# Cross-attention with a sorted mixture of experts: narrower sorted rows, and a new order of routes and tile list in the tail

### What does this kernel compute?

```python
# x: (8, 256, 256), context: (8, 77, 192); 16 heads, 8 experts
x = x + attention(layernorm(x), context) @ Wo + bo
xt = layernorm(x).reshape(tokens, 256)          # (x - m) / sqrt(v + 1e-5)
logits = xt @ router_w + router_b               # 8 experts
probs = softmax(logits)
gate, idx = max(probs), argmax(probs)           # top-1
x = x + gate * (xt @ expert_w[idx] + expert_b[idx])
```

### What does the change do?

A sorted row no longer carries the 256 values of the residual. It carries all 256 normed features, the standard deviation and the mean, and ScalarE rebuilds the residual of a tile as `xn * std + mean` into `ys` before VectorE adds the gated expert output. A row goes from 515 to 261 floats. As the normed features of a row sum to zero, one of them can be replaced by a one that multiplies the bias: before it was the last feature, now it is the first, so the weights have their first row taken from the others and the bias stands in their last row, by DMA at load time. The residual stays in `x_sb`. In the tail the route of batch E-1 comes before the residual of L, the rank and rows of E-1 before the route of E, and the list of tiles before the route of L; the first dense accumulations follow all of this.

```diff
-    X2, GATE, TOKEN, ROW = DM, 2 * DM, 2 * DM + 1, 2 * DM + 2
-    ONE = DM - 1
+    FEAT, ONE, STD, MEAN, GATE, TOKEN, ROW = 1, DM, DM + 1, DM + 2, DM + 3, DM + 4, DM + 5
...
-        TAIL = [("x2T", E - 1, 0), ("oT", L, 0), ("oT", L, 1), ("wo", E, 0), ("aT", L, 0), ("warm", 2, 0), ("wo", L, 0),
-                ("lg", E - 1, 0), ("warm", 5, 0), ("x2T", E, 0), ("warm", 2, 0), ("x2T", L, 0), ("lg", E, 0),
-                ("lg", L, 0), ("rank", E - 1, 0), *dense(0, 1), ("rank", E, 0), *dense(1, 6), *tiles(0, ST),
-                *dense(6, U)]
+        TAIL = [("x2T", E - 1, 0), ("oT", L, 0), ("oT", L, 1), ("wo", E, 0), ("aT", L, 0), ("lg", E - 1, 0),
+                ("wo", L, 0), ("warm", 4, 0), ("rank", E - 1, 0), ("warm", 4, 0), ("x2T", E, 0), ("x2T", L, 0),
+                ("lg", E, 0), ("lg", L, 0), ("rank", E, 0), *dense(0, 6), *tiles(0, ST), *dense(6, U)]
...
+                if k in group_of:
+                    pool.wait_ge(S["rstd2"], k + 1)
+                    g.tensor_tensor(xrow[:, k, :, STD], mv2[:, k, :, 1], rstd2[:, k, :], ALU.mult).then_inc(S["std"], 1)
...
-                    g.tensor_scalar(xrow[:, k, i, 0:ONE], xrow[:, k, i, X2:X2 + ONE], mv2[:, k, i, 0:1],
-                                    rstd2[:, k, i:i + 1], ALU.add, ALU.mult).then_inc(S["xn2"], 1)
+                    g.tensor_scalar(xrow[:, k, i, 0:DM], x_sb[:, k, i], mv2[:, k, i, 0:1], rstd2[:, k, i:i + 1],
+                                    ALU.subtract, ALU.mult).then_inc(S["xn2"], 1)
...
+            def rest_of_tile(n):
+
+                act.wait_ge(s_xs[n % RING], 16 * (n // RING + 1))
+                if n >= RING:
+                    act.wait_ge(s_put[n % RING], 16 * (n // RING))
+                a.activation(ys[n % RING][:], xs[n % RING][:, 0:DM], ACT.Identity, bias=xs[n % RING][:, MEAN:MEAN + 1],
+                             scale=xs[n % RING][:, STD:STD + 1]).then_inc(S["rest"], 1)
...
-                if n >= RING:
-                    dve.wait_ge(s_put[n % RING], 16 * (n // RING))
                 dve.wait_ge(S["y"], n + 1)
+                dve.wait_ge(S["rest"], n + 1)
                 v.scalar_tensor_tensor(out=ys[n % RING][:], in0=bank_of["tile", n, 0][:, 0:DM],
-                                       scalar=xs[n % RING][:, GATE:GATE + 1], in1=xs[n % RING][:, X2:X2 + DM],
+                                       scalar=xs[n % RING][:, GATE:GATE + 1], in1=ys[n % RING][:],
                                        op0=ALU.mult, op1=ALU.add).then_inc(S["y_sb"], 1)
...
             divide(L)
             residual(E)
+            route(E - 1)
             residual(L)
             norm2(E)
             norm2(L)
-            for b in range(E - 1, B):
-                route(b)
-            for b in range(E - 1, L):
-                ranked(b)
-                gates(b)
-                rows(b)
+            ranked(E - 1)
+            gates(E - 1)
+            rows(E - 1)
+            route(E)
+            ranked(E)
+            gates(E)
+            rows(E)
+            tile_list(NG - 1)
+            route(L)
             gates(L)
             shares(L)
             for kind, n, i in TAIL:
                 if kind == "dense":
-                    if n == 2:
-                        tile_list(NG - 1)
                     take_dense(n)
```

More of the change, by code:

```diff
@@ L115, in xattn_moe_kernel @@
         bo_sb = sb("bo_sb", [P, DM])
-        wr_last = sb("wr_last", [P, NE])
-        we_last = sb("we_last", [P, NE, DM])
+        wr_first = sb("wr_first", [P, NE])
+        we_first = sb("we_first", [P, NE, DM])
         ctx_sb = sb("ctx_sb", [SK, B, DC])
@@ L177, in xattn_moe_kernel @@
         xsT = [sb(f"xsT{n}", [P, DM]) for n in range(2)]
-        names = ("idle cleared zeroed ident masks parity slots pick vaug_set wq wk wv bk bq bv wo bo router we wr_less wr_b we_less we_b bqs bkp bvb "
+        names = ("std rest idle cleared zeroed ident masks parity slots pick vaug_set wq wk wv bk bq bv wo bo router we wr_less we_less bqs bkp bvb "
                  "ctxT ctxT_sb kT kz_act kz_dve xT xT_sb q q_sb "
@@ L289, in _ @@
                 sp.dma_start(x_sb[:, b], x_v[b]).then_inc(s_xload[b], 16)
-            sp.dma_start(wr_sb[:], router_w.rearrange("(c p) n -> p c n", p=P)).then_inc(S["router"], 16)
-            sp.dma_start(wr_last[:], router_w[ONE:DM].broadcast_to([P, NE])).then_inc(S["router"], 16)
+            sp.dma_start(wr_sb[:, 0], router_w[FEAT:FEAT + P]).then_inc(S["router"], 16)
+            sp.dma_start(wr_sb[0:P - 1, 1], router_w[FEAT + P:DM]).then_inc(S["router"], 16)
+            sp.dma_start(wr_sb[P - 1:P, 1], router_b.unsqueeze(0)).then_inc(S["router"], 16)
+            sp.dma_start(wr_first[:], router_w[0:FEAT].broadcast_to([P, NE])).then_inc(S["router"], 16)
             for e in range(NE):
-                sp.dma_start(we_sb[:, :, e], expert_w[e].rearrange("(c p) n -> p c n", p=P)).then_inc(S["we"], 16)
-                sp.dma_start(we_last[:, e], expert_w[e, ONE:DM].broadcast_to([P, DM])).then_inc(S["we"], 16)
+                sp.dma_start(we_sb[:, 0, e], expert_w[e, FEAT:FEAT + P]).then_inc(S["we"], 16)
+                sp.dma_start(we_sb[0:P - 1, 1, e], expert_w[e, FEAT + P:DM]).then_inc(S["we"], 16)
+                sp.dma_start(we_first[:, e], expert_w[e, 0:FEAT].broadcast_to([P, DM])).then_inc(S["we"], 16)
+            sp.dma_start(we_sb[P - 1:P, 1], expert_b.unsqueeze(0)).then_inc(S["we"], 16)
             sp.wait_ge(S["zeros"], 1)
@@ L312, in _ @@
                 sp.wait_ge(S["acc"], NE * (i + 1))
-                sp.dma_start(out_v[L][:, i], xrow[:, L, i, X2:X2 + DM]).then_inc(S["out"], 16)
+                sp.dma_start(out_v[L][:, i], x_sb[:, L, i]).then_inc(S["out"], 16)
             sp.wait_ge(S["out"], 16 * T)
@@ L409, in scatter @@
                 pool.wait_ge(S["xn2"], T * (b + 1))
+                pool.wait_ge(S["std"], b + 1)
                 if b == 0:
@@ L418, in scatter, with less_first @@
                                          xrow[:, b, t % T], None).then_inc(s_scattered[group_of[b]], 16)
-            def less_last(e):
+            def less_first(e):
                 if e == 0:
-                    pool.wait_ge(S["we"], 16 * 2 * NE)
-                g.tensor_tensor(we_sb[:, :, e], we_sb[:, :, e], we_last[:, e].unsqueeze(1).broadcast_to([P, C, DM]),
+                    pool.wait_ge(S["we"], 16 * (3 * NE + 1))
+                g.tensor_tensor(we_sb[:, 0, e], we_sb[:, 0, e], we_first[:, e], ALU.subtract).then_inc(S["we_less"], 1)
+                g.tensor_tensor(we_sb[0:P - 1, 1, e], we_sb[0:P - 1, 1, e], we_first[0:P - 1, e],
                                 ALU.subtract).then_inc(S["we_less"], 1)
@@ L451, in _ @@
                 if step == 0:
-                    pool.wait_ge(S["router"], 32)
-                    g.tensor_tensor(wr_sb[:], wr_sb[:], wr_last[:].unsqueeze(1).broadcast_to([P, C, NE]),
+                    pool.wait_ge(S["router"], 64)
+                    g.tensor_tensor(wr_sb[:, 0], wr_sb[:, 0], wr_first[:], ALU.subtract).then_inc(S["wr_less"], 1)
+                    g.tensor_tensor(wr_sb[0:P - 1, 1], wr_sb[0:P - 1, 1], wr_first[0:P - 1],
                                     ALU.subtract).then_inc(S["wr_less"], 1)
@@ L456, in _ @@
                     if 0 <= e < NE:
-                        less_last(e)
+                        less_first(e)
                 for b in SCATTERS.get(step, ()):
@@ L577, in _ @@
                     a.copy(bv_bc[:], bv_sb[:].unsqueeze(2).broadcast_to([P, C, P])).then_inc(S["bvb"], 1)
[L578 to L583, removed]
             for kind, n, c in TAIL:
@@ L590, in _ @@
                     take_aT(n)
-                elif kind == "lg" and n == L:
-                    for b in range(E - 1, B):
-                        exp_logits(b)
+                elif kind == "lg":
+                    exp_logits(n)
                 elif kind == "tile":
@@ L596, in _ @@
                         take_xsT(0)
+                    rest_of_tile(n)
                     if n + 1 < ST:
@@ L611, in moments @@
                 dve.wait_ge(S["ag" + n], T * (b + 1))
-            def to_norm(b, mv_, n):
-                v.tensor_scalar(mv_[:, b, :, 1], mv_[:, b, :, 1], EPS, None, ALU.add)
-                v.tensor_scalar(mv_[:, b, :, 0], mv_[:, b, :, 0], -1.0, None, ALU.mult).then_inc(S["var" + n], 1)
             def first_moments(b):
@@ L620, in first_moments @@
                 moments(b, x_sb[:, b], stats, mv, "1")
-                to_norm(b, mv, "1")
+                v.tensor_scalar(mv[:, b, :, 1], mv[:, b, :, 1], EPS, None, ALU.add)
+                v.tensor_scalar(mv[:, b, :, 0], mv[:, b, :, 0], -1.0, None, ALU.mult).then_inc(S["var1"], 1)
             def norm2(b):
@@ L627, in norm2 @@
                 for i in range(T):
-                    v.tensor_scalar(xrow[:, b, i, 0:ONE], xrow[:, b, i, X2:X2 + ONE], mv2[:, b, i, 0:1],
-                                    rstd2[:, b, i:i + 1], ALU.add, ALU.mult).then_inc(S["xn2"], 1)
```

(19 more changed lines are left out.)

### What does the profiler show before the change?

How to read it: one execution, slowest core, us unless ns; L and a number is a source line. 1 busy time by engine, 2 the same in 40 slices (tenths; PEclk the granted TensorE clock), 3 DMA queues, 4 the chain that set the end, 5 groups by cost and what they waited for, 6 DMA issues and landing times.

```text
span 190.0 us, 4522 instructions
## 1 busy us (share of the span) xinstructions
PE 172.7 (91%) x1533; PEld 119.1 (63%) x1533; DVE 112.7 (59%) x409; ACT 80.5 (42%) x176; POOL 89.0 (47%) x129
## 2 busy tenths in 40 slices
PE   7889888999999999999999999998999089978993
PEld 2566665776876876777776676475743068756650
DVE  0394965348688768928738768147789713433433
ACT  2353356666646646646655646730300022322300
POOL 7446361500950934994870722702043005777771
PEclk9999999999999999999999999999999957999999
DMA  5999999999999961102030110200014377689800
GB/s 146 248 327 337 307 409 377 368 403 393 388 380 396 388 235 64 58 3 111 0 116 0 55 62 3 111 3 0 0 61 162 77 232 226 192 265 300 283 13 28
DMA packets 17319, 35.75 MB, mean 188 GB/s; under 512 B 3047, under 2 KB 8015, under 8 KB 17297
## 3 DMA queue, kind: packets, MB, share of 16 engines
q1 hardware_dynamic: 14320, 29.27, 45.4%
q0 software_dynamic: 2128, 5.53, 7.7%
q10 hardware_dynamic: 850, 0.68, 1.3%
HBM read 12.31 MB, written 24.07 MB: 191 GB/s over the span
## 4 chain that ended last, share of the span: by engine, by line
PE 66%; DMA 12%; DVE 9%; issue 4%; POOL 4%; ACT 3%; SPq 2%; ACTq 0%; DVEq 0%; POOLq 0%
PE s_ps L962 9%; PE bank L1012 8%; PE bank L1052 7%; PE bank L982 7%; PE bank L943 5%; PE bank L1099 4%; PE bank L1039 4%; DMA xs<-sorted_x 4%; DMA bk_sb<-in_L_xattn_bk_dram 3%; PE bank L1080 3%; PE bank L1021 3%; POOL out_dram L432 3%; PE s_ps L966 2%; DMA sorted_x<-xrow,row 2%; DMA out_dram<-ys,xs 2%
## 5 line engine op out<-in xcount | busy, mean ns | idle before, releaser
L544 ACT ACTIVATE probs<-s_ps 77x512 f32<-77x512 f32 x64 | 32.7, 590 | 21.0 <-PE s_ps L966 21.0
L645 DVE TENSOR_REDUCE smax<-bank 128x4 f32<-128x308 f32 x64 | 26.1, 471 | 14.9 <-PE bank L943 14.9
L432 POOL DMA_INDIRECT out_dram<-ys,xs x21 | 20.7, 985 | 20.8 <-DVE ys L797 14.2
L352 POOL TENSOR_TENSOR rstd<-mv,minus_half 128x2 f32<-128x2 f32 x8 | 5.8, 727 | 42.3 <-DVE mv L616 42.3
L962 PE MATMUL s_ps<-qT,kz 32*77 32x256 f32 x256 | 24.5, 389 | 0.6 <-ACT nmaxT L515 0.6
L552 ACT COPY xsT<-s_ps 128x256 f32<-128x256 f32 x21 | 7.8, 372 | 36.3 <-PE s_ps L1090 36.3
L416 POOL DMA_INDIRECT sorted_x<-xrow,row x14 | 14.2, 1014 | 15.0 <-DVE row L747 6.3
L1099 PE MATMUL bank<-we_sb,xsT 128*128 x60 | 18.1, 430 | 0.0
L797 DVE SCALAR_TENSOR_TENSOR ys<-bank,xs 128x256 f32<-128x256 f32 x15 | 7.3, 484 | 17.9 <-PE bank L1099 17.9
L982 PE MATMUL bank<-probs,vaug 77*32 77x256 f32 x256 | 17.4, 386 | 0.0
L1012 PE MATMUL bank<-xnT,wq_sb 128*128 128x256 f32 x64 | 15.4, 384 | 1.4 <-DVE smax L645 0.8
(11 more groups left out here) (154 smaller groups left out, 319.1 us busy)
## 6 DMA issues: line engine op xcount, KB each, us to landing
sorted_x<-zeros SPq DMA_DIRECT2D x11, 1542.0 KB, 23.1
xs<-sorted_x SPq DMA_DIRECT2D x21, 257.0 KB, 3.4
x_sb<-in_x_dram SPq DMA_DIRECT2D x8, 256.0 KB, 8.3
we_sb<-in_L_ffn_expert_w_dram SPq DMA_DIRECT2D x8, 256.0 KB, 5.3
we_last<-in_L_ffn_expert_w_dram SPq DMA_DIRECT2D x8, 128.0 KB, 5.3
ctx_sb<-in_ctx_dram ACTq DMA_DIRECT2D x2, 231.0 KB
out_dram<-ys,xs POOLq DMA_INDIRECT x21, 3.7
wq_sb<-in_L_xattn_Wq_dram SPq DMA_DIRECT2D x1, 256.0 KB, 5.5
```

Of the source, the lines that this page charges most:

```text
L432: g.indirect_dma_start(out_rows[:, :], bass.IndirectOffsetOnAxis(ap=xs[n % RING][:, TOKEN:TOKEN + 1].bitcast(U32), axis=0), ys[n % RING][: ...
L544: a.activation(probs[:, n % U].rearrange("p r s -> p (r s)"), s_ps[r][0:SK, :], ACT.Exp).then_inc(S["exp"], 1)
L645: v.tensor_reduce(smax[:, i, 4 * r:4 * r + 4], bank_of["mx", b, k][:, 0:4 * SK].rearrange("p (h k) -> p h k", k=SK), AX_X, ALU.max).then_i ...
```

### How long did it take before?

| what | value |
|---|---|
| time, median of 3 | 193.29 us (191.43 to 193.63) |
| the profiled execution's own time | 192.06 us |
| its span | 190.0 us |
| TensorE busy | 172.7 us (91%) |
| VectorE busy | 112.7 us (59%) |
| ScalarE busy | 80.5 us (42%) |
| GpSimd busy | 89.0 us (47%) |
| chain that ended last | PE 66%, DMA 12%, DVE 9%, issue 4%, POOL 4% |
| zero fill of `sorted_x` | 11 DMAs of 1542 KB |
| loads of `xs` | 21 DMAs of 257 KB, median 3.4 us to landing |

### Faster or slower?

The kernel now needs 11.4% more time.

The kernel after takes 215.15 us (median of 4, 213.96 to 215.27), against 193.29 us before: the ratio is 1.1144, with a 95% interval of 1.1074 to 1.1214. It is slower by 22 us. The profiled execution took 215.05 us, its span is 213.2 us.

The account below looks back on a forecast made before the run. TensorE was taken to bound the kernel until the last attention step, then the last scatter, loads, tiles and puts. Savings of 2.5, 1.9 and 2 us sum to 6.4, less 0.4, giving 187.3 us, range 184.0 to 190.8.

Parts of the forecast that it names:

- First term: Tail, last scatter: reordered routes start it 2 us earlier, half the bytes land it 0.5 us sooner; 2.5 us saved.
- The 0.4 us taken off: Tail: 0.4 us deducted from the saving for dense accumulations behind the tile list on VectorE, ahead of the first tile's output.
- Second term: Ahead of the first tile: TensorE's gap and low clock (0.62) should go, as dense steps start later; 1.9 us saved.
- Third term: Tail, loads of sorted tiles: half-size rows take about 1 us off each load, over two laps 2 us saved.
- the ring: Tail: slots for loads of sorted tiles, each refilled only after its put has landed; 2 us expected over two laps.
- The rival: Tail: last batch's late route stalls dense steps, TensorE cools longer, puts return nothing; about 196 us, slower by over 2% 0.05.
- The small GpSimd step: Attention part: a small power-and-product step on GpSimd, claimed to run beside busy TensorE, with no time expected from it.

### Why was the prediction wrong?

The prediction was 187.3 us by a shorter tail, with the attention part untouched. The kernel took 215.15 us, 22 us more than before.

**The main cause, and the step that failed.** The prediction said that what the change does in the attention part (half the zero fill, smaller rows, a small step on GpSimd) runs beside TensorE, and expected nothing there. It didn't count the new loads of the weights at all. Shifted by one row, the second half of each expert's weights, and of the router's, has 127 rows instead of 128, and each such load makes the next issue of the same queue take about 5 us (2.5 to 5.5; called a hold here) instead of 0.4, nine times, 45.4 us in all. Everything behind them comes late: the zero fill starts at 63.7 us instead of 21.2. GpSimd then stands 16.9 us for weights and 15.1 us for zeros, its norms behind those waits come late, and TensorE with them: the residual of the last sorted batch starts 29.6 us later than before. Shown both ways: with only these loads cut into 112 and 15 rows the kernel took 189.8 us, 25 us less; with only such loads put into the kernel before, as 127 rows and 1, that took 233.2 us, 40 us more. The number of transfers was not it, as both of these issue 32 loads for the experts.

That the row count matters and the bytes hardly do can be read from the first trace: behind the router's 127 rows of 8 floats the hold is 4.93 us, behind the experts' 127 rows of 256 floats 5.4. And with the rows cut in other places, 126 and 112 held nothing (0.26 and 0.45 us), 122 held 2.65 us and 113 held 3.83 in one place and 1.59 in another. So it isn't simply the number of rows; in its trend the hold goes with the rows that fall to one DMA engine if they are dealt over the largest divisor up to 16 (9 and 7 rows against 61 and 113). That way of dealing is stated by the Trainium skill, page DMA: Bandwidth & Descriptors, section "Why a DMA increments its semaphore by 16 and not by 1". The measured holds agree with it in their trend and not in every size, and why the issue waits at all stays open.

**The tail: the sum right, its terms not.** From the residual of batch E to the end the change saves 62.66 - 56.25 = 6.4 us, against 6.0 forecast (6.4 less 0.4), and as much in the run with the cut loads (6.3). The sum came out partly by luck, as errors of the terms cancel. All times here are taken from that residual.

- First term, the last scatter 2 us earlier and landing 0.5 us sooner: it starts 3.0 us earlier (16.1 to 13.1), and the first load of sorted rows, which waits for it, is issued 3.8 us earlier (20.5 to 16.8). It gave more than forecast.
- What the sum left out: the dense steps, which TensorE now runs without a gap, took the low level of the clock in their turn, a granted 0.50 (1.2 GHz) in the stretch 165 to 170, behind a stretch in which TensorE was busy for 3.56 of 5 us. Their first twelve matmuls took 7.66 us against 5.64 before. So they, and no longer the loads, hold the first tile, which starts only 1.5 us earlier (24.4 to 22.9). The 0.4 us taken off was for accumulations on VectorE; VectorE waits for TensorE there.
- Second term, 1.9 us for the gap and the low clock ahead of the tiles: the gap is gone and the first tiles run at the full clock, 2.4 GHz, as forecast. A tile's four large matmuls took 1.71 us at first in the kernel before and take 1.12 now. From the first tile's start to the first put 1.7 us are saved, and between the first three puts 1.2 us more (3.79 to 2.59). The first put starts 3.3 us earlier in all, where the first two terms and the deduction promised 4.0.
- Third term, 2 us from the ring: from the first put on 3.2 us are saved (33.1 to 29.9), but 1.2 of these are the first three puts just named, whose tiles ran at the low clock before, and 0.9 come after the last put starts. From the third put to the last, where the ring can act, 1.05 us are saved (24.27 to 23.22), half of what was forecast: the puts are now 1.29 us apart without a gap, with loads of 2.31 us against 4.15.

**The rival, wrong as well.** It put the slower case into the tail: the late route of the last batch would stall the dense steps. That route starts at 172.3, behind the tile list, and the dense steps run through without a stall from 167.2 to 180.0. TensorE's clock did fall, but ahead of the dense steps, and the tail is shorter all the same.

**The small GpSimd step.** It was called small; the deviation's product is (0.20 us), but the norm's subtract doubled the norm, from 0.57 to 1.22 us. That was not the main cause, though 22 us of TensorE's waits in the kernel after end at this norm: the norm was the last link of the wait and stood behind the zeros. With the loads cut, these waits shrink to 1.2 us. The attention part then still runs 3.5 us late. Writing the norm with an add brings it back to 0.56 us. The kernel then took 188.4 us against 189.8, a difference that the overlapping intervals don't establish. 3.0 us of the lateness stay; 2.4 of them arise in two batches in which a small VectorE operation of the route lasts as long as a GpSimd add beside it, which the trace shows and no run isolated.

### What carries over to other kernels?

Read every transfer of a change for its row count, above all a shift by one row that makes 128 into 127, and ask what stands behind it in the same queue: an issue that takes 5 us instead of 0.4 shows in the queue's own timeline, and the wait for it shows up tens of us later on another engine. Here two transfers of 112 and 15 rows in place of each one of 127 gave 25 us back. Where the profile says that an engine waited for another's operation, look at what that operation itself waited for; GpSimd's norm looked guilty for 22 us and was mostly next in line. A prediction that goes term by term over the stretch it was made for should still walk through the diff once for all stretches.

### What did the runs show of the hardware?

- The hold is on the issuing queue and goes with the rows of the transfer and hardly with its bytes: 5.4 us behind 127 rows of 1 KB, 4.93 behind 127 rows of 32 bytes, 0.26 behind 126 rows. Equal loads don't hold equally: 127 rows held 2.50 to 5.47 us in the kernel after and 3.79 to 5.34 in the kernel before with such loads, 113 rows 1.59 and 3.83. What sets the size is open.
- On GpSimd a subtract and multiply of 128x256 took 1219 ns and an add and multiply 558 ns; on VectorE the same subtract and multiply took 0.73 us for a pair, no more than with the add.
- A VectorE operation of 0.17 us lasted 1.96 us, to the end of a GpSimd add that overlapped it, in two batches of the run with the norm by add. The Trainium skill, page SBUF — State Buffer, section "SBUF: two separate sides", says that the two engines share a pair of ports which the instruction that starts first holds to its end, also for a VectorE operation with two SBUF inputs beside a GpSimd operation that reads SBUF. Both operations are of that kind and the ends agree (72.84 and 72.80, 88.33 and 88.29). The starts don't fit as plainly: by its record the VectorE operation starts 0.65 us ahead of the add, beside GpSimd's indirect DMA (70.54 to 71.50). No run took the one away from the other.
